# Mixture-of-experts layers around an attention layer: who makes the low parts of the hidden rows, when two experts' weights are loaded, and the order of GpSimd's work

### What does this kernel compute?

```python
def ffn(x, ...):                      # x: the layer norm of the rows
    xn = x * rsqrt(mean(x * x) + eps)
    probs = softmax(xn @ router_w.T)
    topk_p, topk_i = top_k(probs, 2)  # weights: topk_p / sum(topk_p)
    # each expert takes the first 640 rows that chose it
    xg = xf[dispatch]
    gate = silu(einsum('ech,ehi->eci', xg, rg))
    up = einsum('ech,ehi->eci', xg, ru)
    eout = einsum('eci,eih->ech', gate * up, rd)
    routed = zeros.at[dispatch.reshape(-1)].add(eout * weight * valid)
    shared = silu(x @ sg) * (x @ su) @ sd
    return shared + routed
x = x + 0.5 * ffn(layernorm(x)); x = x + attention(layernorm(x)); x = x + 0.5 * ffn(layernorm(x))
```

### What was edited?

Whole down products remain in the first 8 units of each expert layer alone; all others go in three parts. The low parts of h in units 8 to 36 are made by GpSimd, the others by VectorE. The routing's table gets a buffer of its own with runs of 8 equal values, read repeatedly; so the first two experts' weights are loaded right after the first two stored chunks, and GpSimd splits them piece by piece between the low parts of units 10 to 15. GpSimd gathers the rows of six experts first and those of experts 6 and 7 between the later work. It also adds the two read-back contributions of each chunk before VectorE adds their sum to x. Three square constants move to a buffer that is used once.

```diff
+RUN = 8
...
-WHOLE = (*range(3 * SEG), *range(UNITS - 2 * SEG, UNITS))
+WHOLE = tuple(range(SEG))
 SPLIT = [n for n in range(UNITS) if n not in WHOLE]
 ROUTE = 19
 LIST = ROUTE + 17
-PACE = LIST + 3
+LOW_POOL = [n for n in SPLIT if n < LIST + 1]
+LOW_DVE = [n for n in SPLIT if n not in LOW_POOL]
+FIRST = SEG + 2
...
-    words = np.repeat(np.arange(P, dtype=np.float32), TILES).view(np.uint32) >> 16
+    words = np.repeat(np.arange(P, dtype=np.float32), RUN).view(np.uint32) >> 16
...
-                count_b = wraw2[:].rearrange("p u j i -> p (u j i)")[:, 0:2048].bitcast(BF16).rearrange("p (c t) -> p c t", t=TILES)
+                count_w = t_("count", [P, P * RUN // 2])
+                count_b = bcast_at(count_w[:].bitcast(BF16).rearrange("p (c t) -> p c t", t=RUN), 2, TILES // RUN)
+                by_run = lambda ap: ap.rearrange("p c (g t) -> p c g t", t=RUN)
...
-                    eng.wait_ge(S["lo_made"], S0 + SPLIT.index(n) + 1)
+                    if n in LOW_POOL:
+                        eng.wait_ge(S["lo_by_pool"], f * len(LOW_POOL) + LOW_POOL.index(n) + 1)
+                    else:
+                        eng.wait_ge(S["lo_by_dve"], f * len(LOW_DVE) + LOW_DVE.index(n) + 1)
...
-                            if e < 2:
-                                sp.wait_ge(S["cols_made"], 2 * (f + 1))
-                            elif e < 4:
-                                sp.wait_ge(S["w_first"], 2 * f + e - 1)
-                            else:
+                            if 2 <= e < 4:
+                                sp.wait_ge(S["w_first"], 3 * (2 * f + e - 1))
+                            elif e >= 4:
...
+                            if c < 2:
+                                weights(c)
...
-                        def first_weights(e):
-
-                            pool.wait_ge(s_wraw[e], 48 * (f * (NE // 2) + 1))
-                            pool.tensor_copy(ws[e][0][:], wraw[e][:]).then_inc(S["w_first_high"], 1)
-                            pool.wait_ge(S["w_first_high"], 2 * f + e + 1)
-                            for i in range(3):
-                                last = pool.tensor_tensor(ws[e][1][:, i, :], wraw[e][:, i, :], ws[e][0][:, i, :], ALU.subtract)
-                            last.then_inc(S["w_first"], 1)
-
-                        def gather(j):
-                            if j == 0:
+                        def first_weights(e, i):
+
+                            if i == 0:
+                                pool.wait_ge(s_wraw[e], 48 * (f * (NE // 2) + 1))
+                            pool.tensor_copy(ws[e][0][:, i, :], wraw[e][:, i, :]).then_inc(S["w_first_high"], 1)
+                            pool.wait_ge(S["w_first_high"], 3 * (2 * f + e) + i + 1)
+                            pool.tensor_tensor(ws[e][1][:, i, :], wraw[e][:, i, :], ws[e][0][:, i, :], ALU.subtract).then_inc(S["w_first"], 1)
+
+                        def low(n):
+                            at = SPLIT.index(n)
+                            pool.wait_ge(S["h_hi"], S0 + at + 1)
+                            w, r, q = width(n), n % SPLITS, at % SPLITS
+                            pool.tensor_tensor(hs[1][:, q, 0:w], h_[:, r, 0:w], hs[0][:, q, 0:w], ALU.subtract).then_inc(S["lo_by_pool"], 1)
+
+                        def gather_rows(e):
+                            if e == 0:
                                 pool.wait_ge(S["listed"], f + 1)
                                 for c in range(CHUNKS - XR, CHUNKS):
                                     wait_stored(pool, c)
                                 pool.wait_ge(S["wd_stored"], 16 * (f + 1))
-                            pool.wait_ge(S["gu_made"], U0 + PACE + j // 2)
-                            pool.indirect_dma_start(
-                                out=xg[:, j, :], out_offset=None, in_=xn_dram,
-                                in_offset=bass.IndirectOffsetOnAxis(gidx[:, j:j + 1], 0), bounds_check=TILES * P - 1, oob_is_err=False,
-                            ).then_inc(s_xg[j // ST], 16)
-
-                        def split_low(e, part):
-
-                            pool.wait_ge(S["w_high_gu" if part == 0 else "w_high_d"], (NE - 2) * f + e - 1)
-                            rows = (0, 1) if part == 0 else (2,)
-                            for i in rows:
-                                last = pool.tensor_tensor(ws[e % 2][1][:, i, :], wraw[e % 2][:, i, :], ws[e % 2][0][:, i, :], ALU.subtract)
-                            last.then_inc(S["w_low_gu" if part == 0 else "w_low_d"], 1)
+                            for j in range(ST * e, ST * (e + 1)):
+                                pool.indirect_dma_start(
+                                    out=xg[:, j, :], out_offset=None, in_=xn_dram,
+                                    in_offset=bass.IndirectOffsetOnAxis(gidx[:, j:j + 1], 0), bounds_check=TILES * P - 1, oob_is_err=False,
+                                ).then_inc(s_xg[e], 16)
+
+                        def split_low(e):
+
+                            hi, lo, raw = ws[e % 2][0], ws[e % 2][1], wraw[e % 2]
+                            pool.wait_ge(S["w_high_gu"], (NE - 2) * f + e - 1)
+                            pool.tensor_tensor(lo[:, 0, :], raw[:, 0, :], hi[:, 0, :], ALU.subtract)
+                            pool.tensor_tensor(lo[:, 1, :], raw[:, 1, :], hi[:, 1, :], ALU.subtract).then_inc(S["w_low_gu"], 1)
+                            pool.wait_ge(S["w_high_d"], (NE - 2) * f + e - 1)
+                            pool.tensor_tensor(lo[:, 2, :], raw[:, 2, :], hi[:, 2, :], ALU.subtract).then_inc(S["w_low_d"], 1)
+
+                        def sum_back(c):
+
+                            pool.wait_ge(s_back[c], 32 * (f + 1))
+                            pool.tensor_tensor(back[c][:, 0], back[c][:, 0], back[c][:, 1], ALU.add).then_inc(S["r_summed"], 1)
 
                         def put_rows(e):
...
-                        for e in range(2):
-                            first_weights(e)
-                        for j in range(NJ):
-                            gather(j)
-                        for part in range(2):
-                            split_low(2, part)
-                        for e in range(NE):
-                            if e + 3 < NE:
-                                split_low(e + 3, 0)
+                        for n in LOW_POOL:
+                            low(n)
+                            if FIRST <= n < FIRST + 6:
+                                first_weights((n - FIRST) // 3, (n - FIRST) % 3)
+                        for e in range(6):
+                            gather_rows(e)
+                        split_low(2)
+                        put_rows(0)
+                        split_low(3)
+                        put_rows(1)
+                        split_low(4)
+                        gather_rows(6)
+                        split_low(5)
+                        put_rows(2)
+                        split_low(6)
+                        gather_rows(7)
+                        put_rows(3)
+                        split_low(7)
+                        for e in range(4, NE):
                             put_rows(e)
-                            if e + 3 < NE:
-                                split_low(e + 3, 1)
+                        for c in range(CHUNKS):
+                            sum_back(c)
...
-                            if f == 0 and n == 16:
+                            if f == 0 and n == 4:
...
-                                mine.link(dve.tensor_tensor(row1[:, k, :, :], count_b[:, 0:NJ, :], bcast_at(digits[:, 1, k, :], 1, NJ),
+                                mine.link(dve.tensor_tensor(by_run(row1[:, k, :, :]), count_b[:, 0:NJ], by_run(bcast_at(digits[:, 1, k, :], 1, NJ)),
                                                             ALU.is_equal))
...
-                            dve.wait_ge(s_back[c], 32 * (f + 1))
+                            dve.wait_ge(S["r_summed"], C0 + c + 1)
                             xc = x[:, TPB * c:TPB * (c + 1), :]
                             if c < CHUNKS - 1:
                                 dve.wait_ge(S["x_added"], C0 + c + 1)
-                            mine.link(dve.tensor_tensor(xc, xc, back[c][:, 0], ALU.add))
-                            dve.tensor_tensor(xc, xc, back[c][:, 1], ALU.add).then_inc(S["r_added"], 1)
+                            dve.tensor_tensor(xc, xc, back[c][:, 0], ALU.add).then_inc(S["r_added"], 1)
...
-                            if 1 <= n <= UNITS and n - 1 in SPLIT:
+                            if 1 <= n <= UNITS and n - 1 in LOW_DVE:
...
-                                        pe.wait_ge(S["w_first"], 2 * f + e + 1)
+                                        pe.wait_ge(S["w_first"], 3 * (2 * f + e + 1))
...
```

More of the change, by code:

```diff
@@ L59 @@
 LIST = ROUTE + 17
-PACE = LIST + 3
+LOW_POOL = [n for n in SPLIT if n < LIST + 1]
+LOW_DVE = [n for n in SPLIT if n not in LOW_POOL]
+FIRST = SEG + 2
 EARLY_T = 8
-C_ID, C_BEFORE, C_MASK_KQ, C_MASK_QK, C_COS, C_SIN, C_EKEY, C_EOFF = 0, 128, 256, 384, 512, 544, 576, 584
```

(36 more changed lines are left out.)

### What does the profiler show before the change?

One profiled execution on the slowest core, in us unless ns is written; L12 is line 12 of the kernel. 1 busy time (PEld: TensorE's weight loads), 2 busy tenths in 40 slices (PEclk: granted clock), 3 DMA queues, 4 the chain that ended last, 5 costly groups with the idle time before them and its releaser, 6 DMA issues. The chain is left out here.

```text
span 1077.7 us, 18448 instructions
## 1 busy us (share of the span) xinstructions
PE 942.1 (87%) x6627; PEld 679.6 (63%) x6627; DVE 714.8 (66%) x1423; ACT 580.9 (54%) x959; POOL 383.7 (36%) x366
## 2 busy tenths in 40 slices
PE   3999898799953769999989999999699989959998
PEld 2667688699732445555555555554366668959985
DVE  5437686488496887787777887682243685738856
ACT  3444256477313447867666767747344433637742
POOL 2200377677312106161515341000130007767760
PEclk9999999799985789999999999999889989979999
DMA  7150222231320000000000000000113223222118
GB/s 208 40 176 5 87 75 55 68 100 39 109 72 1 1 1 1 2 1 2 3 3 2 2 2 2 2 2 2 50 40 114 71 42 99 55 61 87 59 40 237
DMA packets 79756, 54.40 MB, mean 50 GB/s; under 512 B 13360, under 2 KB 72368, under 8 KB 79408
## 3 DMA queue, kind: packets, MB, share of 16 engines
q1 hardware_dynamic: 73072, 41.25, 13.0%
q0 software_dynamic: 5120, 10.82, 3.4%
q10 hardware_dynamic: 1472, 1.12, 0.4%
HBM read 32.85 MB, written 20.19 MB: 49 GB/s over the span
## 5 line engine op out<-in xcount | busy, mean ns | idle before, releaser
L756 DVE TENSOR_TENSOR h<-ps,silu 128x512 f32<-128x512 f32 (+1 forms) x256 | 150.7, 589 | 202.5 <-ACT silu L486 199.3
L486 ACT ACTIVATE silu<-ps 128x512 f32<-128x512 f32 (+1 forms) x256 | 132.7, 518 | 279.7 <-PE ps L913 279.3
L1371 DVE TENSOR_REDUCE a_negm<-ps 128x1 bf16<-128x384 f32 (+3 forms) x352 | 217.8, 641 | 67.8 <-PE ps L1465 65.1
L1276 ACT ACTIVATE a_pm<-ps 128x1024 f32<-128x1024 f32 x160 | 164.1, 1028 | 78.1 <-PE ps L1486 76.4
L1463 PE MATMUL ps<-a_kt,a_qt 128*128 128x384 bf16 (+3 forms) x512 | 138.1, 312 | 18.0 <-DVE a_negm L1371 16.1
L1484 PE MATMUL ps<-a_qt,a_kt 128*128 128x384 bf16 (+3 forms) x512 | 116.7, 302 | 8.6 <-DMA a_qt<-a_nmt 4.7
L763 DVE TENSOR_TENSOR h_lo<-h,h_hi 128x320 fp32r<-128x320 f32 (+1 forms) x176 | 114.6, 651 | 0.0
L1463 PEld LDWEIGHTS ps<-a_kt,a_qt 128*128 128x128 bf16 x512 | 51.3, 101 | 95.3 <-DVE a_negm L1371 64.8
L913 PE MATMUL ps<-xgthi,whi 128*128 128x320 f32 x256 | 82.0, 320 | 23.9 <-POOL wlo L409 23.9
L1465 PE MATMUL ps<-mask_qk,ident_b 128*128 128x128 bf16 x512 | 100.6, 226 | 0.0
L1500 PE MATMUL ps<-a_pm,a_v 128*32 128x512 f32 (+3 forms) x1024 | 95.5, 444 | 1.1 <-ACT a_yt L1264 1.1
(11 more groups left out here) (236 smaller groups left out, 1949.2 us busy)
## 6 DMA issues: line engine op xcount, KB each, us to landing
routed_rows<-zero SPq DMA_DIRECT2D x16, 512.0 KB, 5.9
first<-routed_rows SPq DMA_DIRECT2D x20, 256.0 KB, 4.9
xn_rows<-xn SPq DMA_DIRECT2D x16, 256.0 KB, 2.4
wraw<-rg SPq DMA_DIRECT2D x16, 256.0 KB, 2.6
wraw<-ru SPq DMA_DIRECT2D x16, 256.0 KB, 3.0
wraw<-rd SPq DMA_DIRECT2D x16, 256.0 KB, 3.7
wraw<-routed_rows SPq DMA_DIRECT2D x12, 256.0 KB, 4.6
x<-x_in SPq DMA_DIRECT2D x4, 512.0 KB, 9.7
```

The costliest lines, as they stand in the source:

```text
L486: act.activation(s_[:, n % 2, 0:width(n)], ps[:, 2 * (n % 2), 0:width(n)], ACT.Silu).then_inc(S["silu_made"], 1)
L756: dve.tensor_tensor(h_[:, n % SPLITS, 0:w], ps[:, 2 * (n % 2) + 1, 0:w], s_[:, n % 2, 0:w], ALU.mult)\
L1276: act.activation(pm[j % 2][:, c, :], ps[:, bank:bank + 2, :].rearrange("p b c -> p (b c)"), ACT.Exp, scale=SC).then_inc(A["exp_made"], 1)
L1371: dve.tensor_reduce(negm[:, t, h:h + w], src, AX, ALU.max, negate=True).then_inc(A["m_reduced"], 1)
```

### How fast was the old version?

| | before |
|---|---|
| time, median of 3 (range) | 1079.19 us (1076.21 to 1079.35) |
| the profiled execution's own time | 1079.55 us |
| its span | 1077.7 us |
| TensorE busy | 942.1 us, 87% |
| TensorE weight load busy | 679.6 us, 63% |
| VectorE busy | 714.8 us, 66% |
| ScalarE busy | 580.9 us, 54% |
| GpSimd busy | 383.7 us, 36% |
| mean granted TensorE clock | 0.943 of full speed |
| TensorE waits for GpSimd's low parts of weights | 11.6 us (first expert layer), 12.3 us (second) |
| TensorE waits for VectorE's columns of the routing's list (L883 on L704) | 3.7 us in each expert layer |

### What was predicted before the run?

The prediction took TensorE to bound both expert layers, nearly without a gap except at the third expert. Gains of 43 us less 11 us given back made -32 us, from 1079.2 to 1047 us, between 1037 and 1060.

### What happened to the run time?

Slower: a run takes 0.67% more time than it did.

The kernel became slower: 1085.40 us against 1078.54 us before (medians of 6 runs each), a ratio of 1.0067 (95% interval 1.0050 to 1.0085). I had forecast 1047 us. The profiled execution took 1087.06 us and its span is 1085.2 us, 7.5 us more than the 1077.7 us of before.

What follows compares the result with a forecast made beforehand.

Steps and rivals of the forecast that it cites:

- The wait before the third expert goes, with its time at half clock: Third expert, both layers: weights split after 30 gathers ends TensorE's waits, -24 us, and the slow-clock loss after them, -5 us.
- Parts instead of whole products: 64 units in both layers: a unit with its down product in parts takes 2.10 us, not 2.26 us; -10 us.
- An emptier VectorE before the list: Before the list: VectorE, rid of the low parts, halves TensorE's wait of 3.7 us a layer; -4 us.
- One more chain at the end of each layer: Last unit of each layer: its down product waits for a high and a low part, 1.3 us each; +3 us.
- Gathers among the experts hold up the scatters: Sixth expert: ten moved gathers delay scatters, so VectorE can't overwrite a result buffer; about 3 us a layer, +6 us.
- Weights in units 10 to 15: Units 10 to 15: GpSimd has over 3 us of work a unit against a little over 2.5 us; +2 us.
- The strongest way to be slower: Units 8 to 36: GpSimd's low part at 3.5 us a unit loses 80 us, ending about 1116 us; slower 0.04.

### Why was the prediction wrong?

The forecast was 1047 us, faster; measured were 1085.4 us, 0.67% slower than before. The change did take the forecast waiting from TensorE (22 us), and lost 34 us elsewhere. The main cause is what it adds to two engines that have no room for it where it is added: elementwise work on GpSimd beside a VectorE that has hardly a gap (the first routing units, the last units), more low parts for VectorE in the last units, and gathers in GpSimd's queue among the experts. VectorE and GpSimd exclude each other: while GpSimd runs an elementwise instruction on SBUF, a VectorE instruction with two SBUF inputs stands still (1.48 us instead of 0.42 us). With GpSimd's low parts of h cut from 512 to 8 columns (from 1.35 to 0.28 us on average), which leaves those products without them, and no wait changed, the kernel took 1073.8 us, 0.9961 of before; with the down products of the last 16 units whole again it took 1073.9 us, 0.9972 of before. Either one alone turns the loss into a gain.

Point by point, for both expert layers together:

- **The wait before the third expert goes, with its time at half clock (forecast -29 us): right in mechanism, 22 us in size.** TensorE's wait of 23.9 us for the weights' low parts is 0.0 after, and the half clock around it, 13.7 us a layer before, lasts 0 and 3.4 us. But GpSimd now makes all three low parts in one go while experts are running, and VectorE's own low part beside them took 4.05 us instead of 0.48 us; the step from unit 60 to 61 is 3.1 and 3.8 us longer. None of this was in the forecast.
- **Parts instead of whole products (forecast -10 us): the size of the step was right, the units it holds for were not.** A unit takes 2.10 us rather than 2.26 where TensorE sets the pace, which gained 2.6 us in units 8 to 20 and 1.9 us in units 104 to 121. In units 20 to 23 and 121 to 127 TensorE wasn't the limit, and there the parts bring VectorE and ScalarE work instead.
- **An emptier VectorE before the list (forecast -4 us): this is the step that failed, by the most of all terms.** The stretch of units 20 to 38, where the routing is worked out and its list made, grew by 8.0 us, and the wait that I had halved, 3.7 us a layer, was still 3.5 us. I had subtracted the low parts from VectorE's time and had not asked what GpSimd's instruction does to VectorE's: routing instructions of 0.42 us became 1.1 to 1.5 us. Fourteen such subtractions a layer put beside the same units of the kernel before, with no one waiting for them, made it 1099.9 us, 1.0204 of before. With the low parts made by VectorE itself the kernel is no better in all (1087.6 us): 3 us a layer gained among the routing units are lost again in units 8 to 20, by a wait of TensorE that is 1.0 us longer and 3.4 us at half clock behind it.
- **One more chain at the end of each layer (forecast +3 us): mis-sized, 11.2 us measured.** I had counted the chain of the last unit and not the load of the six units ahead of it. There VectorE has h, a low part and an addition, and stands beside GpSimd's sums: steps of up to 3.4 us in the second layer, without a gap on VectorE. With GpSimd's sums put back on VectorE there was no gain (1085.4 us), since its four instructions alone need 2.5 us of a unit of 2.1 us; with the products of the last 16 units whole again the last units took what they had taken before. About 2 of the 11.2 us are TensorE's clock, at half in this profile where it was at full speed in three others with the same code there.
- **Gathers among the experts hold up the scatters (forecast +6 us): right mechanism, mis-sized, 11.8 us measured.** VectorE waited 5.4 us for a scatter and TensorE 3.7 us for VectorE, in each layer, where I had put a stall of 3 us. That is 7.4 us; the other 4.4 us are about what the half clock behind the wait costs (3.4 and 6.8 us at half), a cost that I had counted for the wait at the third expert and left out here. With the scatter moved ahead of the gather TensorE waited 2.9 us for the gather instead, and the time stayed at 1084.9 us: the queue is late in either order.
- **Weights in units 10 to 15 (forecast +2 us): no loss to be seen,** as units 8 to 20 gained the full 1.3 us a layer.
- **Not forecast: +2.8 us in the fourth to sixth expert,** where GpSimd splits the gate and up weights of an expert back to back: a low part of VectorE of 0.48 us took 2.62 us beside two of GpSimd's.

The strongest way to be slower that I had named was GpSimd as the pace of units 8 to 36, at 3.5 us a unit. TensorE never waited for GpSimd there (GpSimd itself waited 98.8 us for high parts in all); VectorE was late.

Open: no run undoes both parts together, so how the two gains of about 11 and 10 us add up isn't shown. None takes the splits of the weights apart, so for the 2.8 us and the lateness of unit 61 the trace is the only evidence, and so it is for what the half clock cost.

### What carries over to other kernels?

Before work is moved from VectorE to GpSimd, look at what VectorE runs at that moment: if those instructions read two tensors from SBUF and leave no gap, most of GpSimd's duration can be added to VectorE's time. Here a low part of 1.3 us on GpSimd in place of 0.6 us on VectorE cost 3 us a layer in the routing units. A gain per unit counts only in units where the engine that gains is the pace; add up each engine's instructions in the fullest unit of each stage first. When work is put between other work of an in-order queue, ask what stands behind it; turning two items round only changed which one was waited for here. Count the clock with each wait of TensorE: after waits of 2.7 us, 2.9 us and 3.7 us in these runs it worked at half clock for 3.4 us or more, and every 3.4 us at half clock cost 1.7 us where TensorE set the pace.

### What did the hardware show that I had not expected?

- Where GpSimd's instructions follow on each other, a VectorE instruction isn't always let in between them. A low part of 0.48 us that started 0.30 us after the first of two took 2.62 us, and one that started 0.04 us after the first of three took 4.05 us; one that started 0.69 us after the first of two took 0.94 us, and GpSimd's second then took 1.54 us instead of 1.29 us. What decides it is open: in the second layer a low part that started 0.70 us before the first of three (at 948.92 us, beside the end of a gather) took 4.78 us.
- It goes the other way too, with less effect: a subtraction of 128x512 on GpSimd takes 1.29 us, and 1.60 us where VectorE's instructions of this kind are dense (in the kernel before with the added subtractions, from 98 us on).
- A cast on GpSimd, with one SBUF input, holds VectorE up as a subtraction does: a low part of 0.68 us took 1.08 us beside a cast of 0.61 us.
- VectorE's instructions with one tensor input can be hit as well: a multiplication of 128x1280 bf16 by a value per partition takes 0.55 us before and 1.60 us beside GpSimd's low part after (VectorE at 115.98 us, GpSimd at 115.95 us).
